# One-hot matrices on ScalarE: 21 of 104, in halves of two fields, and look-ups spread one a step

**Profile.** The page is one execution under the profiler, slowest core; times in us unless marked ns, Lnnn a source line. Parts: engine busy times, 40 slices in busy tenths (PEclk is TensorE's granted clock), DMA queues, the critical chain, the costliest instruction groups (busy, mean ns, idle before and its releaser), DMA issues.

```text
span 666.2 us, 13967 instructions
## 1 busy us (share of the span) xinstructions
PE 645.2 (97%) x6232; PEld 186.4 (28%) x6232; DVE 525.5 (79%) x500; ACT 113.5 (17%) x129; POOL 437.3 (66%) x456
## 2 busy tenths in 40 slices
PE   4897999999999999999999999999999999999998
PEld 1333333333222222222222222222222222222243
DVE  6996899999889888787878787878887878788600
ACT  3203554535010011001101011011010110110101
POOL 5777777777777777777777777777777777600000
PEclk9899999999999999999999999999999999999999
DMA  8952120111041111111011101011110111000000
GB/s 230 305 122 54 45 45 13 14 14 15 14 155 15 15 14 15 15 14 15 14 14 15 15 14 15 14 15 15 14 15 15 15 15 14 13 1 1 2 1 0
DMA packets 23909, 22.73 MB, mean 34 GB/s; under 512 B 8165, under 2 KB 22213, under 8 KB 23689
## 3 DMA queue, kind: packets, MB, share of 16 engines
q0 software_dynamic: 14528, 7.70, 8.4%
q1 hardware_dynamic: 9032, 13.60, 7.1%
q10 hardware_dynamic: 288, 0.54, 0.3%
HBM read 21.79 MB, written 0.01 MB: 33 GB/s over the span
## 4 chain that ended last, share of the span: by engine, by line
PE 56%; POOL 27%; issue 10%; DVE 5%; DMA 1%; ACT 1%; DVEq 0%; POOLq 0%; ACTq 0%
POOL rows L446 27%; PE z_ps L665 16%; PE t_ps L638 15%; PE aux_ps L615 9%; PE aux_ps L686 5%; PE t_ps L643 4%; PE t_ps L698 4%; DVE prod L573 2%; DVE onehot L559 2%; PE aux_ps L678 1%; PE aux_ps L693 1%; PE t_ps L702 1%; DMA ids<-in_hot_ids 1%; DVE piece L548 1%; PE z_ps L660 1%
## 5 line engine op out<-in xcount | busy, mean ns | idle before, releaser
L446 POOL DMA_INDIRECT rows<-in_tbl,ids_all x448 | 433.9, 969 | 141.7 <-issue 135.9
L573 DVE TENSOR_TENSOR prod<-t_ps,et_odd 128x1024 f32<-128x1024 f32 x180 | 208.8, 1202 | 51.4 <-PE t_ps L638 43.0
L573 DVE TENSOR_TENSOR prod<-t_ps,et_even 128x1024 f32<-128x1024 f32 x180 | 208.1, 1201 | 31.1 <-PE t_ps L638 26.2
L665 PE MATMUL z_ps<-prod,pick_sb 128*32 128x512 f32 x1560 | 213.8, 606 | 1.7 <-DVE prod L573 1.1
L638 PE MATMUL t_ps<-et_hot,w 32*128 32x512 f32 x704 | 102.6, 640 | 0.0
L615 PE MATMUL aux_ps<-onehot,piece 128*32 128x512 bf16 x1176 | 84.1, 394 | 13.8 <-DVE piece L548 12.4
L665 PEld LDWEIGHTS z_ps<-prod,pick_sb 128*32 128x32 f32 x1560 | 31.7, 108 | 159.3 <-DVE prod L573 140.3
L559 DVE TENSOR_SCALAR onehot<-ids,numbers_raw 128x2048 bf16<-128x2048 int16 (+1 forms) x92 | 62.9, 728 | 1.6 <-DMA ids<-in_hot_ids 1.6
L573 DVE TENSOR_TENSOR prod<-t_ps,et_hot 128x1024 f32<-128x1024 f32 (+1 forms) x40 | 42.7, 1112 | 15.6 <-PE t_ps L643 9.6
L686 PE MATMUL aux_ps<-z_even,w 128*32 128x512 f32 x384 | 55.0, 592 | 0.0
L615 PEld LDWEIGHTS aux_ps<-onehot,piece 128*32 128x32 bf16 x1176 | 35.9, 100 | 67.2 <-issue 29.7
(11 more groups left out here) (43 smaller groups left out, 250.9 us busy)
## 6 DMA issues: line engine op xcount, KB each, us to landing
rows<-in_tbl,ids_all POOLq DMA_INDIRECT x448
ids<-in_hot_ids SPq DMA_DIRECT2D x12, 512.0 KB, 8.7
w<-in_w SPq DMA_DIRECT2D x1, 1792.0 KB
w<-in_pairs SPq DMA_DIRECT2D x2, 576.0 KB, 13.4
w<-in_pairs SPq DMA_DIRECT2D x2, 448.0 KB, 12.1
numbers_raw<-in_hot SPq DMA_DIRECT2D x1, 640.0 KB, 13.9
w<-in_pairs SPq DMA_DIRECT2D x2, 320.0 KB, 11.5
numbers_raw<-in_hot SPq DMA_DIRECT2D x1, 512.0 KB, 8.1
```

The costliest lines, as they stand in the source:

```text
L446: nc.gpsimd.indirect_dma_start(rows[:, q % ROW_SLOTS, b, s * DIM:(s + 1) * DIM], None, x[f"tbl_{field}"], bass.IndirectOffsetOnAxis(ap=ids ...
L573: nc.vector.tensor_tensor(prod[:, g % PROD_SLOTS, 2 * half:2 * half + size, :], ps[:, 0:size, :], et(n, right).unsqueeze(1).to_broadcast([ ...
L665: last = nc.tensor.matmul(z_ps[col * DIM:(col + 1) * DIM, :], pick[:, slot, :], prod[:, g % PROD_SLOTS, u, :], start=(block_ > 0 and g == ...
```

**Timings so far.**

| | before |
|---|---|
| median of 3 runs | 669.33 us (668.78 to 670.96) |
| profiled execution | 668.04 us, span 666.2 us |
| TensorE busy | 645.2 us (97%) |
| VectorE busy | 525.5 us (79%) |
| ScalarE busy | 113.5 us (17%) |
| GpSimd busy | 437.3 us (66%) |
| chain that ended last | PE 56%, POOL 27%, issue 10%, DVE 5% |

**Task.**

```python
def reference(dense_ctx, ids, tbl_0, ..., tbl_39, W_top1, b_top1, W_top2, b_top2, W_top3, L0_rec_W):
    e = jnp.stack([tbl_0[ids[:, 0]], ..., tbl_39[ids[:, 39]]], axis=1)      # (2048, 40, 32)
    _I_IDX, _J_IDX = np.triu_indices(40, k=1)
    vi, vj = e[:, _I_IDX, :], e[:, _J_IDX, :]
    z = jnp.einsum('bke,kef,bkf->bk', vi, L0_rec_W, vj)                     # (2048, 780)
    h = jnp.concatenate([z, dense_ctx], axis=1)
    h = jnp.maximum(h @ W_top1 + b_top1, 0.0)
    h = jnp.maximum(h @ W_top2 + b_top2, 0.0)
    return h @ W_top3
```

**Patch.** ScalarE makes 21 of the one-hot matrices instead of 12: block 4 of each chunk of tile 1, and blocks 1, 4 and 7 (before: 2 and 5) of each chunk of tiles 2 and 3. Each of these is made in two halves of two fields, four instructions instead of two, and the second half is issued one look-up later in ScalarE's order. The look-ups of tiles 2 and 3, which lay one or two a step on steps 4 to 44, lie on steps 5 to 53, most of them one a step; five turns of tile 0 move by up to five steps with them. The work of TensorE is the same.

```diff
--- before.py
+++ after.py
@@ -127,10 +127,10 @@
 
 
 LOOK_UPS = {(1, 0): (0, (7, 1)), (1, 1): (1, (6, 2)), (1, 2): (2, (4, 6)),
-            (2, 0): (4, (2, 2, 2, 1, 1)), (2, 1): (10, (2, 2, 2, 2)), (2, 2): (15, (2, 2, 2, 2, 2)),
-            (3, 0): (21, (2, 2, 2, 1, 1)), (3, 1): (27, (2, 1, 1, 1, 1, 1, 1)),
-            (3, 2): (35, (1, 1, 1, 1, 1, 1, 1, 1, 1, 1))}
-FIRST_TURN_AT = {3: (0, 3), 9: (0, 4), 14: (0, 5), 20: (0, 6), 26: (0, 7), 34: (0, 8), 45: (0, 9), 58: (1, 3)}
+            (2, 0): (5, (1, 1, 1, 1, 1, 1, 1, 1)), (2, 1): (14, (2, 2, 1, 1, 1, 1)), (2, 2): (21, (2, 2, 2, 2, 2)),
+            (3, 0): (27, (2, 1, 1, 1, 1, 1, 1)), (3, 1): (35, (1, 1, 1, 1, 1, 1, 1, 1)),
+            (3, 2): (44, (1, 1, 1, 1, 1, 1, 1, 1, 1, 1))}
+FIRST_TURN_AT = {3: (0, 3), 4: (0, 4), 13: (0, 5), 20: (0, 6), 26: (0, 7), 34: (0, 8), 43: (0, 9), 58: (1, 3)}
 
 
 def beside_first_tile():
@@ -147,7 +147,7 @@
 
 def on_act(n, c, k):
 
-    return n >= 2 and k in (2, 5)
+    return (n == 1 and k == 4) or (n >= 2 and k in (1, 4, 7))
 
 
 TURN_AT = {0: 4, 1: 5, 9: 6, 17: 7, 25: 8, 33: 9}
@@ -196,7 +196,7 @@
 
 def made_to(j):
 
-    return (j + 1 - sum(ON_ACT[:j + 1]), sum(ON_ACT[:j + 1]))
+    return (j + 1 - sum(ON_ACT[:j + 1]), 2 * sum(ON_ACT[:j + 1]))
 
 
 Z_OF = [(n, of[2][0]) for n, of in GROUPS]
@@ -470,15 +470,17 @@
             split_hi(blocks_of(1), raw_loaded[1])
             split_mid(blocks_of(1), 2)
 
-            def compare(j):
+            def compare(j, half):
                 n, c, k = HOT_STEPS[j]
                 u = n * HOT + c
-                act.wait_ge(ids16_loaded[u % IDS_SLOTS], 16 * (u // IDS_SLOTS + 1))
-                act.wait_ge(onehot_used, j - ONEHOT_SLOTS + 1)
-                to = onehot[:, j % ONEHOT_SLOTS, :, :]
-                nc.scalar.activation(to, ids16[:, u % IDS_SLOTS, :, :], ACT.Abs,
+                fields = slice(2 * half, 2 * half + 2)
+                if half == 0:
+                    act.wait_ge(ids16_loaded[u % IDS_SLOTS], 16 * (u // IDS_SLOTS + 1))
+                    act.wait_ge(onehot_used, j - ONEHOT_SLOTS + 1)
+                to = onehot[:, j % ONEHOT_SLOTS, fields, :]
+                nc.scalar.activation(to, ids16[:, u % IDS_SLOTS, fields, :], ACT.Abs,
                                      bias=minus_row_number[:, k:k + 1]).then_inc(distance_made, 1)
-                act.wait_ge(distance_made, made_to(j)[1])
+                act.wait_ge(distance_made, made_to(j)[1] - 1 + half)
                 nc.scalar.activation(to, to, ACT.Relu, bias=1.0, scale=-1.0).then_inc(onehot_made_act, 1)
 
             def take_z(n, b, g):
@@ -489,8 +491,9 @@
             for kind, n, c, k in PLAN:
                 if kind == "hot":
                     j = HOT_STEP[n, c, k] + ahead
-                    if j < len(HOT_STEPS) and ON_ACT[j]:
-                        compare(j)
+                    for half in range(2):
+                        if j - half < len(HOT_STEPS) and ON_ACT[j - half]:
+                            compare(j - half, half)
                 if kind == "z":
                     if n in Z_LAST:
                         take_z(*Z_LAST[n], n)
```

**Estimate beforehand.** The prediction took the pace of the gathers to bound the end: rows 1 to 2 us earlier, with TensorE early enough to use them, gave 669.3 - 1.3 = 668.0 us, with 665.5 to 670.6 holding it 8 times in 10.

**After the run.** About level: a run takes 0.45% more time than it did.

The changed kernel takes 671.93 us (median of 4 runs, 671.73 to 672.16), the kernel before 669.06 us beside it (667.75 to 670.96): ratio 1.0045, 95% interval 1.0032 to 1.0058. It is slower by 2.9 us. The profiled executions took 671.73 and 668.04 us, with spans of 669.9 and 666.2 us: 3.7 us apart.

A forecast was written before the change was run, and what follows sets the result against it.

The forecast's parts named there:

- The path that sets the end runs through the gathers: At 499 us TensorE waits 0.6 us for gathered rows; arriving sooner only lengthens this wait, so gather pace moves the end.
- Each compare taken from VectorE: In the look-up stretch, 9 compares fewer at 0.1 to 0.2 us each bring the gathered rows 1 to 2 us earlier.
- VectorE gets 7.0 us free: 9 x 776 ns off VectorE lets TensorE reach the 499 us wait some microseconds sooner; the rest is lost there.
- Nine more matrices, about 35 us: ScalarE's added one-hot matrices, 1998 + 1911 ns each, fit where it mostly waits for freed one-hot slots.
- The way to a slower time that was named: At two look-ups a step, late ScalarE matrices cost TensorE over 0.6 us: about 671.8 us; slower by over 0.3%, chance 0.17.

**Why the prediction was wrong.**

The main cause: ScalarE's one-hot matrices for tile 1, which fall at 32 to 56 us where TensorE does 6 or 7 look-ups in a step, hold TensorE up. ScalarE needs 4.4 us for a matrix, gets its slot about five look-ups (3.4 us) ahead, and works in order, so its copy of the finished chunk comes 1.6 us late, twice; a third time, at 63 us, six instructions for the next tile's matrices stand ahead of the copy. TensorE's gaps there grew by 1.21, 1.55 and 1.90 us, 4.7 us in all, and the profiled span grew by 3.7 us. With the three matrices of tile 1 back on VectorE and all else as changed, the kernel took 668.85 us against 668.75 us of the kernel before beside it: the whole 2.9 us came back. The 1.90 us of the third gap was not undone by itself, so its share is read from the trace alone; in that kernel, where it stays, gains elsewhere cover it. No run made the matrices of tile 1 whole, so what the halves by themselves cost or save there stays open.

Point by point:

- The path that sets the end runs through the gathers, the prediction said, and what TensorE wins is cut off at 499 us. Read rightly for the kernel before, where TensorE waits 0.6 us for rows (up to 501.6 us; at 499.24 us their transfer starts), but this gave TensorE only 0.6 us in hand, and the argument spoke of gains alone. In the changed kernel TensorE came there 3.7 us later, waited for nothing, and every microsecond lost beyond the 0.6 went through to the end.
- Each compare taken from VectorE, it said, would let the gathers go 0.1 to 0.2 us sooner, 1 to 2 us in all. That compares hold gathers up is right: with every compare made twice the last gather started 11.7 us later, 0.13 us a compare. The size came out too (the last gather 2.1 us sooner than in one profile of the kernel before, 1.3 us than in the other), but partly by luck: it is the net of two things, of which the prediction had one. With ScalarE's part alone the last gather started 2.0 to 2.8 us sooner although each gather took 3 ns longer; with the new places alone it started 2.8 to 3.6 us later. It was worth nothing, since TensorE came 4.4 us late to the place where it had waited for rows.
- VectorE gets 7.0 us free, so TensorE would arrive some microseconds sooner. This step failed. From its first turn of gathered rows, at 63 us before, to the first rows of tile 1, at 224 us, the changed kernel made up 0.9 of the 5.1 us it was behind, and a fourth late copy of ScalarE cost it 0.9 us on the way. TensorE was busy over 99% of that stretch in both kernels, and VectorE's busy share of 93% before did not mean that TensorE went at VectorE's pace.
- Nine more matrices, about 35 us, would fit into a stretch where ScalarE mostly waits, so their cost to TensorE was put at nothing. This is the step that turned the sign: they cost it 4.7 us of gaps. It was reckoned as a sum over the stretch of 75 to 200 us; three of the nine lie before it, at 30 to 67 us, where ScalarE's busy time went from 6.8 to 20.9 us of 37. Not the sum but the latency of one matrix, and its place ahead of the copy, counted. The halves were also dearer than the whole: 4.4 us a matrix instead of 3.9 us. The kernel before had shown the place: one whole matrix ahead of ScalarE's copy at 62.23 us made TensorE's gap there 2.7 us, 2.0 us longer than the one at 51 us.
- The way to a slower time that was named, ScalarE's matrices late and the loss past TensorE's 0.6 us, at 671.8 us, is what happened (671.93 us). Only the place was another: the dense look-ups of tile 1 (6 or 7 a step), not those two a step. It was given 0.17. That its 671.8 us came so close is luck, since no sum stood behind the size.

The two parts of the change, made alone, were each slower than the kernel before, and their losses do not add up to that of the whole. With the new places alone it took 672.55 us (671.85 to 673.14, which overlaps the changed kernel's 671.73 to 672.16): the gathers issued 2.6 us later, and TensorE waited 3.5 us for rows. With ScalarE's part alone it took 673.67 us: TensorE's gaps were those of the changed kernel, and at tile 1 it was 2.5 us later still, 1.6 us of that by the clock of this execution. In the changed kernel TensorE waits for rows nowhere. It comes 4.4 us late, and by an estimate from these figures that is late enough even for the rows of the kernel with the new places alone, which came 0.6 + 2.6 = 3.2 us after TensorE's arrival in the kernel before. Why look-ups spread one a step cost the gathers more than dense ones stays open: about 1.4 to 2.3 us are not the base pace, in two pairs of kernels by one profile each, and profiles scatter by as much.

When the copy was put ahead of the one-hot half, the kernel took 669.13 us, 2.8 us less than the changed one; 2.6 us of the gaps came back as waits for the matrix itself.

**What to carry to other kernels.**

Before work is moved to an idle engine, look at what else that engine does in order, and who waits for it: a 0.6 us copy that frees the one bank TensorE needs next is worth more than 35 us of idle time around it. Reckon the time from when the buffer comes free to when the result is needed, at the densest place and not on the average. Where one chain is only 0.6 us ahead of another, a reading of "gains are cut off here" says nothing about losses.

**What the runs showed of the hardware.**

TensorE's granted clock falls to half behind gaps of a few microseconds. The changed kernel behind the 4.6 us gap at 63 us (stretch; PE busy, granted clock, DMA share, GB/s):

```profile
66.00:68.00 2.00, 0.41 (x2) 0.67 0.07 9
68.00:70.00 2.00, 2.00 (x36) 0.50 0.09 16
70.00:72.00 2.00, 2.00 (x24) 0.50 0.11 16
72.00:74.00 2.00, 2.00 (x32) 0.62 0.12 16
```

0.50 is 1.2 GHz. A turn of four matmuls took 1.09 us there, against 0.64 us at the same place before, where the clock fell behind a gap of 2.7 us only after the turn had begun; this 0.45 us and the 4.66 us of gaps make the 5.1 us at the first turn. The 3.5 us wait for rows at 500 us, with the new places alone, had the same end: 1.08 us for the turn behind it, and the kernel, 3.0 us late there, 4.0 us late at the last turn.

The place of the first half-clock stretch, and with it its cost, varies from one execution to another of the same kernel. In some the 102 matmuls that begin at 26.6 us take 6.66 us, in others 8.3 us, and the unchanged kernel, profiled twice, showed both (0.98 us apart in time, 1.7 us at tile 1). In the first the granted clock was 0.70 of full speed at 20 to 24 us and 1.00 at 28 to 32 us, in the second it was 1.00 and 0.70. With ScalarE's copy of a chunk put ahead of the one-hot half, three executions lie at 667.7 to 668.0 us and seven at 668.9 to 669.3 us. So differences of about 1 us between the times of single profiles were not read as effects of an edit.
